# Starting the FFN of batch 0 with its first ready group, and adding b_o in the prologue

### What is the reference?

```python
emb = silu(sin_emb(timestep)) @ W_ada + b_ada
scale, shift = split(emb[:, None, :], 2, axis=-1)
x = ln(src) * (1.0 + scale) + shift                     # x1 in the kernel
q, k, v = heads(x @ Wq + bq), heads(x @ Wk + bk), heads(x @ Wv + bv)
scores = einsum('bhqd,bhkd->bhqk', q / sqrt(HEAD_DIM), k) + attention_bias
scores = where(src_mask, -inf, scores)
ctx = merge(softmax(scores) @ v)
x = x + (ctx @ Wo + bo)                                 # x2
h = ln(x) * g2 + beta2                                  # xn, then hT
u = h @ W1 + b1
return x + ((u * sigmoid(1.702 * u)) @ W2 + b2)
```

### What was edited?

- In the prologue GpSimd adds b_o to each group's x1 and writes the sum to a new buffer of one group, `x1_b_o`; the store of x1 takes it from there. The four additions of b_o after the attention go.
- The projections write their sums to other banks, and the four groups of TensorE's, ScalarE's, VectorE's and GpSimd's small steps are put in a new order. `project(0)` comes ahead of the last `back`.
- TensorE begins `up` of batch 0, group 0 when that group's hT is there. The transposes of group 1's xn and `project(3)` come in the middle of batch 0's `up`, those of groups 2 and 3 between its two `down`s. VectorE adds the projections of groups 2 and 3 between its gate steps; ScalarE normalises these groups after batch 0's activations.
- Low parts of W_2 come before those of W_1, and hT of batch 1 takes the place that ctxT has.
- The FFN's loops over b are written out.

```diff
+        x1_b_o, b_o_row = early_sb("x1_b_o", [P, GT, D]), early_sb("b_o_row", [P, D])
...
+            (b_k, as_columns("bk")), (b_v, as_row("bv", D)), (b_o_row[:, :], as_row("bo", D)),
...
@@ -273,9 +274,9 @@
 
             def store_x1(k):
                 b, g = divmod(k, NG)
-                sp.wait_ge(x1_ready, k + 1)
+                sp.wait_ge(x1_b_o_ready, k + 1)
                 sp.dma_start(x1_dram[b, g * GN:(g + 1) * GN, :].rearrange("(c p) d -> p c d", p=P),
-                             x1[:, b, g * GT:(g + 1) * GT, :]).then_inc(x1_saved, 16)
+                             x1_b_o[:, :, :]).then_inc(x1_saved, 16)
 
             store_x1(0)
             for k in range(B * NG):
...
-            pool.wait_ge(x1_ready, B * NG)
+            for i in range(B * NG):
+                b, g = divmod(i, NG)
+                pool.wait_ge(x1_ready, i + 1)
+                if i > 0:
+                    pool.wait_ge(x1_saved, 16 * i)
+                pool.tensor_tensor(x1_b_o[:, :, :], x1[:, b, g * GT:(g + 1) * GT, :], over(b_o_row[:, :], GT),
+                                   ALU.add).then_inc(x1_b_o_ready, 1)
             pool.wait_ge(mask_done, T)
             for m in range(QK * NG, QK * NG * B):
...
+        def proj_bank(g, i):
+
+            return (4, 5, 7, 6)[2 * g + i]
+
+        def xn_bank(k, c):
+
+            return (0, 6, 0, 2)[k] + c
+
...
@@ -903,28 +919,12 @@
 
         @block.gpsimd
         def _(pool):
-            pool.wait_ge(rows_in, 2 * 16)
-
-            def add_rows(k, row, done):
+            def add_b_2(k):
                 x2_g = x2[:, k // NG, (k % NG) * GT:(k % NG + 1) * GT, :]
-                pool.tensor_tensor(x2_g, x2_g, over(row, GT), ALU.add).then_inc(done, 1)
-
-            for k in range(GROUPS):
-                pool.wait_ge(x1_back[k // NG], 16)
-                add_rows(k, b_o, x1_biased)
-
-            pool.wait_ge(pt_ready[1], T + T * U)
-            pool.wait_ge(w_hi_ready, 2)
-            pool.tensor_tensor(w_1_lo[:, :, :], w_1[:, :, :], w_1_hi[:, :, :].bitcast(F32), ALU.subtract)\
-                .then_inc(w_1_split, 1)
-            pool.wait_ge(w_hi_ready, 3)
-            pool.tensor_tensor(w_2_lo[:, :, :], w_2[:, :, :], w_2_hi[:, :, :].bitcast(F32), ALU.subtract)\
-                .then_inc(w_2_split, 1)
-            for k in range(GROUPS):
                 pool.wait_ge(xn_ready, k + 1)
-                add_rows(k, b_2, x2_biased)
-            pool.sem_inc(gated_split, STAGED)
-            with pool.Fori(0, B) as b:
+                pool.tensor_tensor(x2_g, x2_g, over(b_2, GT), ALU.add).then_inc(x2_biased, 1)
+
+            def split_gated(b):
                 for g in range(NG):
                     for f in range(FC):
                         pool.wait_ge(gated_hi_ready, FC * NG * b + FC * g + f + 1)
+            pool.wait_ge(pt_ready[1], T + T * U)
+            pool.wait_ge(w_hi_ready, 2)
+            pool.tensor_tensor(w_2_lo[:, :, :], w_2[:, :, :], w_2_hi[:, :, :].bitcast(F32), ALU.subtract)\
+                .then_inc(w_2_split, 1)
+            pool.wait_ge(w_hi_ready, 3)
+            pool.tensor_tensor(w_1_lo[:, :, :], w_1[:, :, :], w_1_hi[:, :, :].bitcast(F32), ALU.subtract)\
+                .then_inc(w_1_split, 1)
+            pool.wait_ge(rows_in, 16)
+            pool.sem_inc(gated_split, STAGED)
+            for b in range(B):
+                split_gated(b)
+                for k in range(NG * b, NG * (b + 1)):
+                    add_b_2(k)
+
...
-            act.activation(rstd3[:, 0:1], ident[:, 0:1], ACT.Sqrt)
-            copy_ctxT(0)
-            copy_ctxT(1)
-            save_raw(act, U - 1)
-            split_weight(w_1_hi, w_1)
-            copy_ctxT(2)
-            normalise_x2(0)
-            copy_ctxT(3)
-            split_weight(w_2_hi, w_2)
-            normalise_x2(1)
-            copy_hT(0)
-            normalise_x2(2)
-            copy_hT(1)
-            normalise_x2(3)
-            act.activation(sig[:, 0, 0:1], ident[:, 0:1], ACT.Sigmoid)
-            copy_hT(2)
-            copy_hT(3)
-            act.wait_ge(b_1s_ready, 1)
-            act.sem_inc(sig_ready, 2)
...
+            act.sem_inc(sig_ready, 2)
+            split_weight(w_2_hi, w_2)
+            copy_ctxT(0)
+            copy_ctxT(1)
+            split_weight(w_1_hi, w_1)
+            save_raw(act, U - 1)
+            act.activation(sig[:, 1, 0:1], ident[:, 0:1], ACT.Sqrt)
+            deviation_x2(0)
+            copy_ctxT(2)
+            normalise_x2(0)
+            copy_hT(0)
+            copy_ctxT(3)
+            deviation_x2(1)
+            act.activation(sig[:, 0, 0:1], ident[:, 0:1], ACT.Sigmoid)
+            normalise_x2(1)
+            copy_hT(1)
+            act.wait_ge(b_1s_ready, 1)
+            activate(0)
+            deviation_x2(2)
+            deviation_x2(3)
+            normalise_x2(2)
+            normalise_x2(3)
+            act.activation(sig[:, 0, 0:1], ident[:, 0:1], ACT.Sigmoid)
+            act.wait_ge(gated_split, STAGED + NG * FC)
+            copy_hT(2)
+            copy_hT(3)
+            activate(1)
...
+            def add_proj(k, i):
 
                 b, g = divmod(k, NG)
-                dve.wait_ge(x1_biased, k + 1)
-                for i in range(2):
-                    dve.wait_ge(proj_ready, 2 * k + i + 1)
-                    pair = x2[:, b, g * GT + 2 * i:g * GT + 2 * i + 2, :]
-                    nc.vector.tensor_tensor(
-                        pair, banks[:, 4 + 2 * g + i, :].rearrange("p (c d) -> p c d", c=2), pair,
-                        ALU.add).then_inc(x2_ready, 1)
-                    dve.wait_ge(x2_ready, 4 + 2 * k + i + 1)
-                    for c in range(2):
-                        t = g * GT + 2 * i + c
-                        last = nc.vector.bn_stats(stats3[:, b * T + t, :], x2[:, b, t, :])
+                dve.wait_ge(x1_back[b], 16)
...
+            def gate(b, g, late_sums):
+
+                for f in range(FC):
+                    n = FC * NG * b + FC * g + f
+                    dve.wait_ge(gated_split, n + 1)
+                    dve.wait_ge(sig_ready, 2 + n + 1)
+                    nc.vector.scalar_tensor_tensor(unsplit[:, f % STAGED, :], banks[:, f % UP_BANKS, :],
+                                                   b_1[:, f:f + 1], sig[:, f % 2, :],
+                                                   ALU.add, ALU.mult).then_inc(gated_ready, 1)
+                    if f in late_sums:
+                        add_proj(NG + g, late_sums.index(f))
...
+            nc.vector.tensor_scalar(b_1s, b_1, 1.702, None, ALU.mult).then_inc(b_1s_ready, 1)
             split_ctxT(0)
             split_ctxT(1)
+            add_proj(0, 0)
             invert_sums(dve, U - 1)
             normalise(dve, U - 1)
-            nc.vector.tensor_scalar(b_1s, b_1, 1.702, None, ALU.mult).then_inc(b_1s_ready, 1)
-            add_and_norm(0)
+            add_proj(0, 1)
+            variance_x2(0)
+            shift_x2(0)
             split_ctxT(2)
-            add_and_norm(1)
+            for i in range(2):
+                add_proj(1, i)
+            variance_x2(1)
+            split_hT(0)
+            shift_x2(1)
             split_ctxT(3)
-            add_and_norm(2)
-            split_hT(0)
-            add_and_norm(3)
             split_hT(1)
+            dve.wait_ge(hT_split, DC * NG)
+            gate(0, 0, (3, 6))
+            gate(0, 1, (3, 6))
+            variance_x2(2)
+            variance_x2(3)
+            shift_x2(2)
+            shift_x2(3)
+            add_down(0, 0)
             split_hT(2)
             split_hT(3)
+            add_down(0, 1)
             dve.wait_ge(hT_split, DC * GROUPS)
...
+            for g in range(NG):
+                gate(1, g, ())
+            for g in range(NG):
+                add_down(1, g)
...
             pe.wait_ge(w_o_split, 1)
             project(0)
+            back(pe, U - 1)
+            project(1, (0,))
             pe.wait_ge(raw_saved, 1 + U)
             pe.wait_ge(ctx_stored, 1 + U)
-            pe.wait_ge(ctxT_lo_ready, DC * NG)
+            project(1, (1,))
             transpose_ctx(pe, 2)
-            project(1)
             transpose_ctx(pe, 3)
+            pe.wait_ge(ctxT_lo_ready, DC * 3)
+            transpose_xn(0)
             project(2)
-            transpose_xn(0)
+            pe.wait_ge(w_1_split, 1)
+            up(0, 0, range(2))
+            pe.wait_ge(x2_ready, 4 + 2 * NG)
+            transpose_xn(1)
+            pe.wait_ge(ctxT_lo_ready, DC * GROUPS)
+            up(0, 0, range(2, FC))
+            pe.wait_ge(hT_saved, DC * NG)
             project(3)
-            pe.wait_ge(ctxT_lo_ready, DC * GROUPS)
-            transpose_xn(1)
-            pe.wait_ge(x2_ready, 4 + 2 * GROUPS)
+            up(0, 1)
+            pe.wait_ge(w_2_split, 1)
+            pe.wait_ge(x2_ready, 4 + 2 * (NG + 1))
+            down(0, 0)
+            pe.wait_ge(gated_ready, UP_BANKS + NG * FC)
             transpose_xn(2)
             transpose_xn(3)
```

(103 more changed lines are left out.)

49 lines of the change are left out of this document (11 added, 38 removed).

### Where does the old version spend its time?

One profiled execution on the slowest core, in us unless ns is written; L12 is line 12 of the kernel. 1 busy time (PEld: TensorE's weight loads), 2 busy tenths in 40 slices (PEclk: granted clock), 3 DMA queues, 4 the chain that ended last, 5 costly groups with the idle time before them and its releaser, 6 DMA issues.

```text
span 726.6 us, 17572 instructions
## 1 busy us (share of the span) xinstructions
PE 679.0 (93%) x5640; PEld 476.4 (66%) x5640; DVE 546.3 (75%) x1005; ACT 574.6 (79%) x821; POOL 558.3 (77%) x290
## 2 busy tenths in 40 slices
PE   3788879999999999999999999999999996799997
PEld 1345556666666666666666666666666665689897
DVE  4775768888888888888888888888888869661331
ACT  2477769999989899989989998999999874991550
POOL 4006688999989999898999998899999956482460
PEclk9799989999999999999999999999999999799999
DMA  8975499989999998999999999999999820000001
GB/s 272 374 250 174 145 321 295 298 291 298 296 300 320 292 295 293 284 303 311 311 290 295 301 295 286 316 304 287 307 284 294 301 95 1 1 0 31 29 0 58
DMA packets 68441, 172.53 MB, mean 237 GB/s; under 512 B 9408, under 2 KB 26304, under 8 KB 68416
## 3 DMA queue, kind: packets, MB, share of 16 engines
q1 hardware_dynamic: 66304, 164.86, 70.6%
q10 hardware_dynamic: 1152, 4.19, 1.5%
q0 software_dynamic: 960, 3.15, 1.2%
HBM read 161.69 MB, written 10.49 MB: 237 GB/s over the span
## 4 chain that ended last, share of the span: by engine, by line
PE 79%; DVE 9%; issue 6%; ACT 3%; DMA 1%; DVEq 0%; POOL 0%; SPq 0%
PE banks L774 28%; PE banks L763 14%; PE banks L787 13%; PE banks L1174 6%; PE banks L1159 6%; PE banks L522 4%; DVE big L690 3%; PE banks L760 2%; PE banks L240 2%; DVE ring L672 2%; PE banks L579 1%; ACT ctx_all L957 1%; PE banks L497 1%; DMA ring<-in_bias 1%; DVE shift L1050 1%
## 5 line engine op out<-in xcount | busy, mean ns | idle before, releaser
L639 POOL TENSOR_TENSOR ring<-ring,neg_mask 128x1024 f32<-128x1024 f32 x224 | 472.4, 2148 | 40.4 <-DMA ring<-in_bias 40.3
L672 DVE CUSTOM_DVE_ANT_0 ring<-banks,ring 128x1024 f32<-128x1024 f32 x256 | 312.3, 1220 | 72.6 <-issue 59.9
L714 ACT ACTIVATE ring<-ring,neg_max 128x1024 f32<-128x1024 f32 x256 | 294.7, 1151 | 37.1 <-DVE neg_max L672 29.9
L774 PEld LDWEIGHTS banks<-ident,ring 128*128 128x128 f32 x2048 | 237.8, 141 | 67.0 <-DVE big L690 15.2
L774 PE MATMUL banks<-ident,ring 128*128 128x128 f32 x2048 | 269.8, 275 | 5.3 <-DVE big L690 2.6
L735 ACT ACTIVATE big<-banks 128x512 f32<-128x512 f32 x320 | 182.1, 589 | 15.5 <-PE banks L774 15.5
L763 PE MATMUL banks<-k_st,q_st 128*128 128x512 bf16 x512 | 153.7, 382 | 2.8 <-DVE big L479 1.1
L787 PE MATMUL banks<-big,v_st 128*32 128x256 f32 x2048 | 136.8, 386 | 0.0
L690 DVE COPY big<-banks 128x512 f32<-128x512 f32 x192 | 131.0, 682 | 3.0 <-PE banks L774 3.0
L787 PEld LDWEIGHTS banks<-big,v_st 128*32 128x32 f32 x2048 | 53.8, 109 | 44.0 <-issue 21.3
L763 PEld LDWEIGHTS banks<-k_st,q_st 128*128 128x128 bf16 x512 | 42.5, 98 | 51.1 <-DVE neg_max L672 36.2
(11 more groups left out here) (121 smaller groups left out, 545.2 us busy)
## 6 DMA issues: line engine op xcount, KB each, us to landing
ring<-in_bias SPq DMA_DIRECT2D x248, 512.0 KB, 4.8
q_st<-q_parts SPq DMA_DIRECT2D x64, 96.0 KB, 4.4
ring<-in_bias ACTq DMA_DIRECT2D x8, 512.0 KB, 16.1
k_st<-k_parts SPq DMA_DIRECT2D x64, 64.0 KB, 4.3
k_st<-k_parts SPq DMA_DIRECT2D x32, 96.0 KB, 4.2
ctx_all<-in_x SPq DMA_DIRECT2D x2, 1024.0 KB, 10.1
big<-in_mask SPq DMA_DIRECT2D x2, 1024.0 KB, 23.4
w<-in_W POOLq DMA_DIRECT2D x2, 1024.0 KB, 13.4
```

What stands on the lines that cost most here:

```text
L639: pool.tensor_tensor(ring[:, t, :], ring[:, t, :], neg_mask[:, bass.ds(u // H, 1), t, :].rearrange("p o k -> p (o k)"), ALU.add).then_inc( ...
L672: nc.vector.tensor_tensor_reduce(out=ring[:, t, :], in0=banks[:, s:s + 2, :].rearrange("p b n -> p (b n)"), in1=ring[:, t, :], scale=-1.0, ...
L714: act.activation(ring[:, t, :], ring[:, t, :], ACT.Exp, scale=-1.0, bias=neg_max[:, parity, t:t + 1]).then_inc(probs_ready, 1)
L774: last = nc.tensor.transpose(banks[:, pt_bank(half, t), k * P:(k + 1) * P], ring[:, t, kt * P:(kt + 1) * P], ident[:, :])
```

### How fast was the old version?

| what | value |
|---|---|
| median of 3 runs (lowest to highest) | 726.75 us (725.14 to 728.2) |
| the profiled execution's own time / its span | 728.6 us / 726.6 us |
| TensorE busy, whole span | 679.0 us (93%) |
| VectorE, ScalarE, GpSimd busy | 546.3 (75%), 574.6 (79%), 558.3 (77%) |
| TensorE busy in 600-610, 610-620, 620-631 us | 8.36, 4.55, 5.97 us |
| TensorE busy in 631-722.3 us | all but 0.11 us |
| granted clock in the same 600-610, 610-620, 620-631 us, and in 631-654.3 | 1.00, 0.86, 0.81, and 0.93 of full |
| last product of the attention (L787 x64) | 594.30 to 597.94 us |
| one matmul of `project` (L1114), in the profile's pipelined time | 311 ns x58, 301 ns x29 |
| stores of x1 (L277), from issue to landing: shortest, median, longest | 3.2, 10.1, 17.9 us |
| issued at | 22.61 (two of them, queued to 30.58), 46.39, 60.26 us |
| first matmul of the first head's scores (L763) | 75.80 us |

### Did it help?

The edit saved 1.1% of the run time.

The changed kernel takes 719.72 us (median of 4 runs, 719.53 to 720.26) and the kernel before, measured beside it, 726.81 us (725.14 to 728.2): the ratio is 0.9892, with a 95% interval of 0.9872 to 0.9912. The change makes the kernel 1.1% faster. The profiled execution took 719.79 us, its span is 718.0 us. The profiled execution of the kernel before took 728.6 us, 1.8 us above the median of that kernel, so what follows from setting the two traces side by side is good to about 2 us: they differ by 8.6 us in span, the medians by 7.1 us.

What follows compares the result with a forecast made beforehand. The prediction took TensorE's wait on small steps before the FFN (598 to 631 us) as what counts: 726.75 less about 10 us in the epilogue plus 2 us in the prologue gives 718.5 us, between 712.5 and 724.5 us.

Steps and rivals of the forecast that it cites:

- 10 us in the epilogue: From the attention's last product to the end: starting up early, less the work given back, should gain about 10 us.
- 2 us in the prologue: Prologue: b_o additions on GpSimd, waiting for stores, delay its third part and the first heads; counted as 2 us lost.
- what is given back: Work pushed into the FFN: three xn transposes at up to 1.97 us and project(3) at 2.9 us, together 7 to 9 us.
- `up` would begin near 614 us: Epilogue: after group 0's norm, transpose, hT copies and splits, up begins near 614 instead of 630.92 us, 17 us sooner.
- activations would start near 620 us: Batch 0's FFN: ScalarE must first copy hT of group 1, so its activations start near 620 us.
- a chain of small steps: From 598 to 631 us TensorE waits on small VectorE and ScalarE steps while all four groups are normalised.
- ScalarE's activations lag behind `up`: Batch 0's up: ScalarE's 1.32 us a block against TensorE's 1.46 hardly catches up; project(3) and the transposes fill the lag.
- the additions of b_o wait for each other's stores: Prologue: with one buffer each 2.37 us addition waits for the store before; GpSimd's third part starts 1 to 5 us later.
- The strongest way to a slower kernel: Additions and stores end near 69 us, second head's bias loads come 7 us later, up stalls 5 us more: 731 us.
- The other half of that path: In the slower-kernel case, batch 0's up stalls on ScalarE for 5 us more.

### Why was the prediction right, and where it was so for another reason?

The forecast was 718.5 us, as 726.75 less 10 us in the epilogue and plus 2 us in the prologue (the terms give 718.75). Measured were 719.72 us against 726.81 us: 7.1 us less, where the forecast had 8. In the profiled executions the epilogue, from the end of the attention's last product to the end of the span, went from 128.7 to 117.7 us (11.0 us less), and that last product ended at 600.31 instead of 597.94 us (2.4 us later). That makes 8.6 us; the traced execution of the kernel before lay 1.8 us above that kernel's median, so each share below is known to about 2 us.

- **The main cause is that TensorE begins the FFN of batch 0 early, on small steps that nothing holds up.** In the changed kernel `up` starts at 615.85 us, 15.5 us after the attention's last product; before, it started 32.6 us after it (630.57 us). With b_o in the prologue and the small steps re-ordered nearly as in the change, but the norms of all four groups still first, `up` started 26.3 us after it, the epilogue took 122.2 us, and the kernel 726.03 us, no faster than the 726.02 us of before. So of the 11.0 us, 6.5 come from the small steps and 4.5 from the early start on top of them, and with the prologue's cost paid the small steps alone make no faster kernel. The early start with the small steps left as they were was not run.
- **The start and what is given back.** That `up` would begin near 614 us was right (615.85, of which 2.4 us are the later end of the attention), and so was that activations would start near 620 us (622.93, less the same 2.4 us). Given back are 6.1 us, 102.2 us from the start of `up` to the end of the span against 96.0 us before; the forecast had 7 to 9 us. Project(3) cost 2.87 us, as forecast from the pace of `down`. The transposes were cheaper than 1.97 us each: 1.08 us for group 1's and 1.75 us for the two of batch 1, at a granted clock of 1.00. Before, the transpose of 1.97 us ended a pause, and the mean granted clock in the 11 us up to 631 was 0.81. The forecast also left out that batch 0's `up` began at a low clock before (0.60 of full from 631 to 635 us) and took 23.42 us, where batch 1's takes 21.79 us; the early start saves these 1.6 us. The clock still costs something in the changed kernel: TensorE paused for 2.35 us before group 0's transpose, its granted clock was 0.52 from 611.7 to 615.2 us, near the 1.2 GHz level, and project(2) took 4.4 us where project(0) took 3.1.
- **The step that the forecast left out.** The prediction called the stretch from 598 to 631 us a chain of small steps, and laid all 10 us to skipping it. It did not read that three of those steps, of 2.19, 1.36 and 4.25 us for 4 or 8 columns, were held until a long instruction of GpSimd ended. Without GpSimd the last two take 0.17 and 0.16 us. The longest stood in group 1's norm, and the activations wait for group 1 in the changed kernel too. The forecast start of the activations, near 620 us, leaves no room for such a hold, without saying so. The total was still right, because it took the start from group 0's norm, which lies ahead of the longest hold, and because the change freed that hold as well, which the forecast had not looked at: that part is luck.
- **The forecast said that ScalarE's activations lag behind `up`, and that project(3) and the transposes fill the lag.** That was nearly right: TensorE waited 0.41 us before group 1's transpose and 1.63 us for the first gates, and never after that. What the early start is worth was understated. With `up` made to wait for group 1 as well, and nothing else changed, the kernel took 728.14 us and its epilogue 125.1 us, 7.4 us more than the changed kernel. After the pause TensorE had a granted clock of 0.65 from 626 to 631 us, and eight blocks took 13.12 us instead of 10.91.
- **The prologue: size right, reason half right.** The forecast said that the additions of b_o wait for each other's stores, so that GpSimd's third part starts 1 to 5 us later. It started 3.6 us later (65.31 against 61.74 us). Only the addition of group 1 waited for a store, 16.87 us. The last one waited for VectorE's x1, which came 2.7 us later: 1.9 us of that are a VectorE step (0.29 us before, 2.20 us now) that the addition of group 1 held up, and the last addition itself takes 2.35 us. With the addition of b_o left out altogether the kernel took 716.7 us, 3.0 us less, with four executions of each and a spread of 3.8 us in that kernel's four.
- **The strongest way to a slower kernel**, additions and stores delaying the second head's bias loads by 7 us for 731 us, is a real mechanism at half that size: the loads start 3.7 us later (93.31 against 89.65 us). The other half of that path, 5 us more of waiting for ScalarE in batch 0's `up`, came to the 2.0 us of waits named above. With the addition of group 1 begun 4 us later, VectorE's step was free and the first scores came 1.9 us sooner, yet the bias loads started at 98.59 us, 8.9 us later than before, and the kernel took 725.01 us.

What stays open: in the three kernels that keep the old epilogue the last product ended at 602.3 to 602.6 us, in the changed kernel and in the one with `up` waiting for two groups at 600.3 and 600.9 us, though all five have the same prologue. The second head's bias loads differ in the same sense (94.5 to 95.0 against 93.3 and 94.0 us), and one trace of each doesn't tell chance from cause. The 4.5 us between the early start and its absence are epilogue alone; by the times it is 6 to 7 us. How much of the 6.5 us of the small steps comes from the holds, which were 7.3 us of the chain before, and how much from the new order, no run separates: with the holds inside the norms freed but the old order mostly kept, the epilogue was only 2.8 us shorter, as other waits took their place.

### What carries over to other kernels?

When a stage begins with a chain of small steps for several groups, let the engine that sets the end begin with the first group that is ready, and give it enough work to bridge the gap to the second: here the pause cost its own length and the clock after it. Before that, look in the timeline for small steps that last microseconds, and for what the neighbouring engine does meanwhile. Where stores and the next stage's first loads share one queue, follow a delayed store down that queue: here a first product 1.9 us earlier was worth nothing, since the second head's loads started 5.3 us later.

### What was not expected of the hardware?

- A VectorE instruction on 4 columns took 4.25 us beside a GpSimd subtraction on 2048 columns, and 0.16 us otherwise. It ended with GpSimd's in all three cases of the kernel before, and a step on 8 columns took 3.44 us in the kernel with the weights split early. The steps with an input from PSUM (0.68 us at 601.43 us, 0.67 us at 602.81 us), and the statistics (0.75 us for two at 602.14 us), kept their length beside the same instructions.
- The hold reaches whichever such instruction comes next. In the changed kernel the addition of b_o at 41.94 us held a scalar operation on 256 columns, 2.20 us in place of 0.29. In the kernel before with b_o in the prologue as its only change, the addition came at 42.69 us, the scalar operation had just gone through in 0.29 us, and the four steps behind it, with two inputs in SBUF each, took 3.64 us in place of 1.67.
- In the changed kernel the store of x1 issued at 25.10 us took 16.7 us to land, and kept the next addition from starting for 16.87 us. The mean busy share of the DMA engines was 0.93 from 25 to 42 us. The shortest of the four stores landed in 3.2 us.
